# Wider TensorE tiles in two Fourier steps of a convolution tower

### What does this kernel compute?

```python
for i in range(nl):                       # nl = 4
    h_ft = jnp.fft.rfft2(h)
    w_c = spec_wr[i] + 1j * spec_wi[i]
    out_modes = jnp.einsum('bixy,ioxy->boxy', h_ft[:, :, :mx, :my], w_c)   # mx = my = 16
    spec = jnp.fft.irfft2(out_modes, s=(H, W))
    conv = lax.conv_general_dilated(h, conv_w[i], (1, 1), 'SAME', dimension_numbers=dn)
    conv = conv + conv_b[i][None, :, None, None]
    h = leaky(spec + conv)
```

### Which lines change?

The inverse y step wrote its 64 outputs as two products of 32 (the loop over `h`); now one product has all 64. The forward columns step took the two values of `i`, neighbours in `ft` and in the output's partitions, in two products of 32 outputs; now one product takes both. The operands' values, the streamed columns (256 and 64), the outputs and their places in PSUM stay as they were.

```diff
@@ columns_forward
                 for kyb in range(4):
                     for ri in range(2):
                         for h in range(2):
-                            for i in range(2):
-                                k0, g = ri * MODES + 4 * kyb + 2 * h + i, 64 * h + 32 * i
-                                z = mm(columned(n)[g:g + 32, 64 * kyb:64 * kyb + 64], ft[:, k0, :], ey[:, ri, :],
-                                       start=(ri == 0), stop=(ri == 1))
+                            k0, g = ri * MODES + 4 * kyb + 2 * h, 64 * h
+                            z = mm(columned(n)[g:g + 64, 64 * kyb:64 * kyb + 64],
+                                   ft[:, k0:k0 + 2, :].rearrange("p k c -> p (k c)"), ey[:, ri, :],
+                                   start=(ri == 0), stop=(ri == 1))
@@ columns_back
                 for m in (0, 2, 1, 3):
                     il, ri = m // 2, m % 2
-                    for h in range(2):
-                        for cg in range(2):
-                            g = 64 * il + 32 * h
-                            z = mm(backed[g:g + 32, cg, 256 * ri:256 * ri + 256],
-                                   iy[64 * cg:64 * cg + 64, m, 32 * h:32 * h + 32],
-                                   zt[64 * cg:64 * cg + 64, :, 2 * p:2 * p + 2, :].rearrange("p k b o -> p k (b o)"),
-                                   start=True, stop=True)
+                    for cg in range(2):
+                        g = 64 * il
+                        z = mm(backed[g:g + 64, cg, 256 * ri:256 * ri + 256], iy[64 * cg:64 * cg + 64, m, :],
+                               zt[64 * cg:64 * cg + 64, :, 2 * p:2 * p + 2, :].rearrange("p k b o -> p k (b o)"),
+                               start=True, stop=True)
```

### Where does the old version spend its time?

The page is one execution under the profiler, slowest core; times in us unless marked ns, Lnnn a source line. Parts: engine busy times, 40 slices in busy tenths (PEclk is TensorE's granted clock), DMA queues, the critical chain, the costliest instruction groups (busy, mean ns, idle before and its releaser), DMA issues.

```text
span 1103.3 us, 49166 instructions
## 1 busy us (share of the span) xinstructions
PE 1035.3 (94%) x22676; PEld 553.7 (50%) x22676; DVE 597.0 (54%) x632; ACT 457.9 (42%) x895; POOL 162.8 (15%) x312
## 2 busy tenths in 40 slices
PE   5899999899999999899999999899999999999985
PEld 2555555555455445555555554634443434466653
DVE  5577888655555556655556666311221333277754
ACT  3345655323334334223334443233444343556525
POOL 2022212011111111011111111111212112121100
PEclk9899999999999999999999999999999999999999
DMA  9288888479888888589889888477776555100000
GB/s 321 50 206 204 207 187 222 141 206 264 250 253 260 241 225 232 161 215 263 256 258 272 253 228 238 129 172 184 187 179 141 135 131 118 33 7 2 1 2 20
DMA packets 67005, 194.50 MB, mean 176 GB/s; under 512 B 22288, under 2 KB 24848, under 8 KB 59536
## 3 DMA queue, kind: packets, MB, share of 16 engines
q1 hardware_dynamic: 54512, 138.38, 46.6%
q0 software_dynamic: 12288, 52.97, 17.8%
HBM read 138.32 MB, written 52.95 MB: 173 GB/s over the span
## 4 chain that ended last, share of the span: by engine, by line
PE 85%; DVE 6%; issue 4%; ACT 2%; SPq 2%; DMA 1%; DVEq 0%; ACTq 0%
PE psum L687 16%; PE psum L673 15%; PE psum L719 12%; PE psum L701 7%; PE psum L658 5%; PE psum L645 5%; PE psum L591 4%; PE psum L578 4%; PE psum L630 2%; PE psum L735 2%; PE psum L743 1%; SPq L404 1%; DMA wspec<-in_spec 1%; DVE wspec L1430 1%; DVE vt L1362 1%
## 5 line engine op out<-in xcount | busy, mean ns | idle before, releaser
L1145 ACT ACTIVATE x_now<-psum,conv_bias 128x512 f32<-128x512 f32 x256 | 156.7, 687 | 377.9 <-PE psum L701 289.7
L1362 DVE STREAM_TRANSPOSE vt<-psum 128x1024 f32<-128x1024 f32 x64 | 126.0, 1969 | 172.1 <-PE psum L645 172.1
L1333 DVE STREAM_TRANSPOSE xt<-x_now 128x1024 f32<-128x1024 f32 x100 | 199.3, 2031 | 15.5 <-ACT x_now L1145 9.0
L1339 DVE STREAM_TRANSPOSE ft<-psum 128x1024 f32<-128x1024 f32 x50 | 100.8, 2017 | 190.7 <-PE psum L578 190.7
L687 PE MATMUL psum<-halo,conv 64*32 64x512 f32 x3072 | 188.9, 593 | 5.3 <-issue 5.2
L673 PE MATMUL psum<-halo,conv 128*128 128x512 f32 x384 | 182.3, 609 | 1.0 <-ACT x_now L1145 0.7
L515 POOL DMA_DIRECT2D activations<-x_now x192 | 94.4, 492 | 599.7 <-PE psum L687 408.4
L355 ACT ACTIVATE spec<-psum 32x128 f32<-32x128 f32 x372 | 143.5, 386 | 71.2 <-PE psum L591 67.3
L719 PEld LDWEIGHTS psum<-dft,vt 64*64 64x64 f32 x8192 | 130.0, 135 | 74.1 <-issue 72.8
L719 PE MATMUL psum<-dft,vt 64*64 64x64 f32 x8192 | 145.3, 221 | 0.8 <-issue 0.8
L673 PEld LDWEIGHTS psum<-halo,conv 128*128 128x128 f32 x384 | 67.3, 188 | 88.9 <-issue 80.1
(11 more groups left out here) (172 smaller groups left out, 796.5 us busy)
## 6 DMA issues: line engine op xcount, KB each, us to landing
halo<-activations SPq DMA_DIRECT2D x768, 132.0 KB, 3.4
activations<-x_now POOLq DMA_DIRECT2D x192, 264.0 KB, 4.1
wspec<-in_spec SPq DMA_DIRECT2D x64, 256.0 KB, 5.5
xcol<-in_xcol SPq DMA_DIRECT2D x16, 384.0 KB, 5.3
x_now<-in_ser SPq DMA_DIRECT2D x2, 1024.0 KB, 7.0
spec<-in_onehot SPq DMA_DIRECT2D x8, 256.0 KB, 5.4
wspec<-in_causal SPq DMA_DIRECT2D x8, 256.0 KB, 6.0
tower_out<-ft POOLq DMA_DIRECT2D x64, 8.0 KB, 3.5
```

The source lines that it names most:

```text
L1145: copy(x_now[:, k, 16 * u:16 * u + 16, 0:G], acc[u].rearrange("p (i j) -> p i j", j=G), ACT.Prelu, bias=conv_bias[:, l:l + 1], alpha=SLOPE ...
L1333: vec.transpose(xt[:, 32 * m:32 * m + 32, :], src).then_inc(s_xt, 1)
L1362: vec.transpose(vt[:, k].rearrange("p h r o -> p (h r) o").rearrange("p y o -> p o y"), backed.rearrange("p a b -> p (a b)").rearrange("p ...
```

### What were the times without the change?

| what | value |
| --- | --- |
| time, median of 3 runs | 1103.02 us (1101.64 to 1108.11) |
| span of the profiled execution | 1103.3 us |
| TensorE products busy | 1035.3 us (94%), 22676 passes |
| TensorE weight loads busy | 553.7 us (50%), 22676 |
| VectorE busy | 597.0 us (54%) |
| ScalarE busy | 457.9 us (42%) |
| chain that ended last | TensorE 85%, VectorE 6%, issue 4% |
| of it, inverse y step (L645) | 5% |
| of it, forward columns step (L591) | 4% |

### What was expected?

TensorE was taken as the bound where the change acts. 1103 us plus 6 for the forward columns step minus 1 for fewer instructions summed to 1108; predicted 1107 us, range 1095 to 1117.

### Faster or slower?

Change in run time: -0.46%.

The kernel after the change took 1099.64 us (median of 20 runs, 1095.49 to 1102.35) against 1103.87 us before on the same chips: a ratio of 0.9954, 95% interval 0.9937 to 0.9972. It is faster by 4.2 us in the medians, where some 4 us more had been forecast; the time lies inside the range.

The account below looks back on a forecast made before the run.

Parts of the forecast that it names:

- wrong sign: Whole kernel: forecast slower, 1107 us from 1103; chances 0.10 faster by over 1%, 0.72 within 1%, 0.18 slower by over 1%.
- TensorE is the bound where the change acts, and its products follow one another without a wait: A pair's span of some 13.7 us: TensorE sets the time, its products following one another without a wait.
- One microsecond off for fewer instructions: Whole kernel: 1 us off in sum for fewer instructions, with changes between tile shapes costing a little and saving a little.
- The inverse y step takes 0.86 us again: Inverse y step: sixteen passes of 54 ns in place of thirty-two of 26.9 ns, 0.86 us again, nothing saved.
- such a drain: Entering the 64x64 inverse step from 64x32 products: 0.16 us in each of 48 pairs (8 us), giving 1117 us.
- The forward step costs 1.15 us in place of 1.03: Forward columns step: 32 passes at the mode mix's 36.1 ns, 1.15 us instead of 1.03; over 50 steps 6 us more.

### Why the prediction had the wrong sign

The main cause of the measured gain, first: TensorE stopped less often for lack of instructions. It gets its instructions by DMA, in packets of 16 KB for 256 of them (queue 8 in the profile), beside some 240 GB/s of data on the same 16 DMA engines. At its pace of some 690 instructions in a middle pair (the work on two images in layers 2 and 3; 13.73 us when nothing stops it, 13.94 us after the change) it now and then ran out. In the profile before, 28 middle pairs took 16.5 us more than 28 times the shortest; with 5248 fewer instructions in the whole kernel (96 fewer in each middle pair) they took 4.0 us more than 28 times theirs. That is 12.5 us saved, and the wider tiles' own price in 30 middle pairs is 30 times 0.21, 6.3 us.

Three things show that it is the fetch. The stops stand at one place: in the middle layers before, 11 gaps of over 0.4 us, 11.6 us in sum, lie right behind instruction 449 beyond 256 for each packet landed earlier, and each ends 1.29 to 1.52 us after the next packet landed. With the kernel before left as it was and only its loads of the convolution's halo cut to a sixteenth (DMA engines busy at 0.44 in place of 0.86), the 16.5 us fell to 3.8. With 96 instructions a pair put back into the kernel after, by cutting convolution products in two, its 4.0 us rose to 17.4, beside a longer clean pair that has another reason; with 96 semaphore counts a pair in their place they rose to 38.6 us, 30.1 of them behind the same instruction.

Point by point:

- *TensorE is the bound where the change acts, and its products follow one another without a wait.* The first half is right. The second held for the pair that was looked at, not for the stage: 15 of the 28 middle pairs before were longer than 13.73 us by over 0.1 us, up to 16.23 us.
- *One microsecond off for fewer instructions.* This is the step that failed. The term was named and had the right sign; it was set at 1 us without a row behind it and is about 12.5 us in the middle layers of the two profiles. The forecast added 6 us for the forward step and took off 1 us for this term, and the term taken as the small one was the large one.
- *The inverse y step takes 0.86 us again.* Right for the rate, wrong for the borders. It took 1.02 us behind 64x32 products (0.16 more) and 0.87 us in place of 1.02 in the first layer, behind 64x64 products. The prediction had such a drain, with the right 0.16 us, but only as the way to a slower kernel: the 0.16 us came, in some 45 pairs, 7 us, less 2 us in the first layer, and was more than paid for.
- *The forward step costs 1.15 us in place of 1.03.* Too much: 1.08 us. That no time is saved by half the products was right, its weight loads being busy 32.6 ns each (52.1 us over 1600) against 15.1. The 36.1 ns a pass came from one block of the mode mix, 9.23 us for 256 passes, and part of that block ran at TensorE's lower clock. The blocks ahead of layers 3 and 4 in the kernel before, and the one ahead of layer 2 in the kernel after, took less (start us, us, what):

```profile
454.45 7.69 PE psum L630 x256
...
692.85 7.69 PE psum L630 x256
```

```profile
205.34 7.69 PE psum L630 x256
```

  The windows of the block that was read and of the next one before (the third number from the end is the granted clock, as a share of 2.4 GHz):

```profile
209.24:218.47 9.23, 9.23 (x264) 9.16 (x271) 3.75 (x3) 0.00 (x0) 0.00 (x0) 0.82 0.02 5
454.45:462.14 7.69, 7.69 (x264) 7.62 (x272) 3.75 (x3) 0.00 (x0) 0.00 (x0) 1.00 0.14 45
```

  From 209.40 to 212.90 us the mean was 0.51, so 1.2 GHz nearly throughout. Of 21 such blocks in seven profiles six had a mean clock of 0.81 or 0.82 and took 9.1 to 9.2 us, and 15 had the full clock and took 7.7 to 7.9 us. At the full clock it is 30.0 ns a pass; 32 of them are 0.96 us. What the other 0.12 us of the 1.08 are was not separated. Over 50 steps the price was 2.5 us, not 6.
- *The whole.* TensorE's own price of the change was some 7 us in sum (2.5 for the forward step, 5 for the inverse one), close to the forecast's 6, but by luck: the forward step was priced 3.5 us too high, and the 5 us of the inverse step were set at nothing. What turned the sign is the term for instructions. Over the whole of the two profiled executions the gaps of over 0.4 us behind count 449 fell from 20.4 to 12.4 us, and another 1.5 us between them is the lower clock in the mode mix ahead of layer 2, which no run ties to the change.

What stays open. With the forward step changed alone the kernel gained as much as with both (ratio 0.9945), and with the inverse step alone as well (0.9957), though it removes 2048 instructions and the other 3200. Stops fall much faster than the count of instructions, and not in its order. Why a given packet is late was not found; with the semaphore counts added the stops were longest though the DMA engines were less busy than before. With the halo loads cut, the two kernels took the same time (1085.92 and 1085.15 us), not 5 to 9 us more for the wider tiles: the kernel before kept 3.8 us of stops in its middle layers and came 5.3 us later to the first of them. Of these 5.3 us, 1.6 are stops of over 0.4 us at the place named (none in the other kernel), and the rest was not separated. So it is shown that the wider tiles cost TensorE time in each clean middle pair, and not that the whole kernel would be slower without stops. The two profiles also differ by 8.6 us against the change in the last layer and behind it; one execution each cannot say how much of that is regular.

### What carries over to other kernels?

Where TensorE runs many small products beside busy DMA engines, its instructions are traffic with a deadline: look at queue 8, at time put down to "issue", and above all at the spread of equal stages, not at the shortest of them. Fewer products can then be worth more than their own time. Keep neighbours in one tile shape, too: the same 64x64 step gained 0.15 us behind 64x64 products and lost 0.16 us behind 64x32 ones. And take a price per pass from several groups of the same shape, with the granted clock of each beside it: of two equal blocks of the mode mix, one took 7.69 us and the other, with a mean granted clock of 0.82, 9.23 us.

### What did the runs show of the hardware?

- A packet of queue 8 carries 16 KB, and TensorE ran 256 to 257 instructions for each in every kernel. The stops of the middle layers lie right behind instruction 449 over 256 for each packet landed earlier, in every kernel that had them, and TensorE went on 1.2 to 1.7 us after the next packet had landed.
- Weight loads in 128x64 tiles were busy twice as long as in 128x32 (32.6 and 15.1 ns each), and halving the products of the step that uses them saved nothing (1.08 us against 1.03).
- Cutting 24 products of 512 columns into two of 256 each lengthened a clean pair by 0.69 us, although 256-column passes in the same 64x32 tiles take 26.9 ns each elsewhere, half of a long one.
- Counting up a semaphore is not free on TensorE: with 96 in a pair, the shortest pair rose from 13.94 to 19.9 us, 62 ns for each.
